# Causal masks of the transposed scores as products on TensorE, fill first in the work order, GpSimd's long work behind it

## The edit

GpSimd's select goes. Where a pair of key tiles lies on the diagonal, one bf16 product of the identity with a mask of zeros and -3e38 is added to both tiles of a head's transposed scores in PSUM, before the exponential: 64 products of 128 columns in all. The mask comes with the parameters and is cast by VectorE once. The scheduler puts the fill's units ahead. GpSimd subtracts the weights' rounded halves (w_rests), and forms the deviations for the residual, only once all of x1_normal is done. The key operand is set by ScalarE instead of GpSimd, the weights' DMAs wait for both parameter loads, and the second parameter load for the first chunk of x. The warm-up products read a tile of their own. FILLED is 0, so that no filler product is put in. Estimated durations in work_order change as well.

```diff
 WARM_UP = 16
+FILLED = 0.0
+FILL_FIRST = 25.0
...
-    pool("consts", 0, 2.5)
-    for n in range(2 * NG + 1):
+    pool("consts", 0, 2.6)
+    for n in range(NC):
         pool("clears", n, 0.9)
+    pool("ones", 0, 0.8, ("clears", NC - 1))
+    for n in range(NG):
+        act("keys_set", n, 1.05, *if_(n == 0, ("consts", 0)))
     for c in range(NC):
-        sp("x_loaded", c, 0.45, 3.3)
...
-        pool("w_rests", n, 0.68, ("w_heads", n // 4 * 2 + n % 2))
+        pool("w_rests", n, 0.68, ("w_heads", n // 4 * 2 + n % 2), *if_(n == 0, ("x1_normal", NC - 1)))
     for h in range(2):
-        pool("x1_deviation", h, 0.98, ("x1_variance", 2 * h + 1))
+        pool("x1_deviation", h, 0.98, ("x1_variance", 2 * h + 1), ("x1_normal", NC - 1))
...
-        for s, (mm, i) in enumerate(SELECTS):
-            if mm == m:
-                pool("select", s, 0.68, ("exponential", m * HG + i + SELECT_HEADS - 1))
-        pe("context", m, HG * sum(max(0.08, w / 1900) for w in widths) / 1.0, ("exponential", m * HG + HG - 1),
-           *if_(CAUSAL[m], ("select", CAUSAL_UNTIL[m] * HG // SELECT_HEADS - 1)),
+        pe("context", m, 0.1 + HG * sum(w / 2250 for w in widths), ("exponential", m * HG + HG - 1),
...
+    fill = {"x_stats", "x_moments", "x_variance", "x_root", "x_normal", "x_bias", "turn", "turned", "forms", "values",
+            "squares", "values_out", "square_sum", "features", "coeff", "mix", "mix_out", "x1", "x1_stats", "x1_moments",
+            "x1_variance", "x1_root", "x1_normal", "turn1", "turned1", "qk", "v", "heads", "v_out", "rests", "rows"}
...
-            chosen.append(min(((at, u) for at, u in some if at <= first + 0.05), key=lambda x: -far[x[1]]))
+            chosen.append(min(((at, u) for at, u in some if at <= first + 0.05), key=lambda x: -far[x[1]] - FILL_FIRST * (x[1][0] in fill)))
...
                     if c == NC - 1:
+                        sp.wait_ge(sem("mix_params_loaded"), 16)
+                        sp.wait_ge(sem("later_params_loaded"), 16)
                         for n, w in enumerate((w1, w2)):
                             sp.dma_start(w_s[n][:, :, :], w).then_inc(w_in[n], 16)
...
                 def clears(n):
-                    if n < NG:
-                        g_.memset(kop[:, n, :], -1.0).then_inc(sem("clears"), 1)
-                    elif n < 2 * NG:
-                        at = chunk(n - NG)
-                        g_.memset(vop[:, at, :, :], 0.0).then_inc(sem("clears"), 1)
-                    else:
-                        pool.wait_ge(sem("clears"), 2 * NG)
-                        g_.memset(vop[:, :, :, HD:HD + 1], 1.0).then_inc(sem("clears"), 1)
-                        for e in range(EXPERTS):
-                            g_.memset(rank[:, e:e + 1], float(EXPERTS - e))
-                        g_.memset(table_seed[:, :], 0.0)
-                        g_.memset(euler[:, :], math.e).then_inc(sem("rank_made"), 1)
+                    g_.memset(vop[:, chunk(n), :, :], 0.0).then_inc(sem("clears"), 1)
+                def ones(_):
+                    for e in range(EXPERTS):
+                        g_.memset(rank[:, e:e + 1], float(EXPERTS - e))
+                    g_.memset(table_seed[:, :], 0.0)
+                    g_.memset(euler[:, :], math.e).then_inc(sem("rank_made"), 1)
+                    pool.wait_ge(sem("clears"), NC)
+                    g_.memset(vop[:, :, :, HD:HD + 1], 1.0).then_inc(sem("ones"), 1)
...
                     pool.wait_ge(sem("w_heads"), n // 4 * 2 + which + 1)
+                    if n == 0:
+                        pool.wait_ge(sem("x1_normal"), SEQ // P)
                     g_.tensor_tensor(w_rest[which][:, e, :].bitcast(F32R), w_s[which][:, e, :], w_head[which][:, e, :],
                                      ALU.subtract).then_inc(sem("w_rests"), 1)
...
                     at = slice(h * TQ, (h + 1) * TQ)
                     pool.wait_ge(sem("x1_variance"), 4 * (h + 1))
+                    pool.wait_ge(sem("x1_normal"), SEQ // P)
                     g_.tensor_tensor(rstd1[:, at], ve1[:, at], power[:, :], ALU.pow).then_inc(sem("x1_deviation"), 1)
...
-                def select(s):
-
-                    m, i = SELECTS[s]
-                    c, j = PAIRS[m]
-                    first = tile_of(c, j)[1]
-                    pool.wait_ge(sem("exponential"), m * HG + i + SELECT_HEADS)
-                    d = probs_of(m)[:, i:i + SELECT_HEADS, :].rearrange("p h (s q) -> p (h s) q", q=first)[:, :, 0:BLOCK]
-                    own_keys = d[0:BLOCK]
-                    g_.affine_select(out=own_keys, in_=own_keys, compare_op=ALU.is_ge, fill=0.0, base=0,
-                                     pattern=[[0, 2 * SELECT_HEADS], [1, BLOCK]], channel_multiplier=-1)\
-                        .then_inc(sem("triangle"), 1)
-                    pool.wait_ge(sem("triangle"), s + 1)
-                    g_.tensor_scalar(d, d, seen, None, ALU.min).then_inc(sem("select"), 1)
...
+                def mask_cast(_):
+                    dve.wait_ge(sem("later_params_loaded"), 16)
+                    v.tensor_copy(unseen[:, :, :], unseen_f.unsqueeze(1).to_broadcast([P, 2, BLOCK]))\
+                        .then_inc(sem("mask_cast"), 1)
...
                 a.dma_start(mix_s[:, :], mix_params).then_inc(sem("mix_params_loaded"), 16)
+                act.wait_ge(x_in[0], 16)
                 a.dma_start(hidden_s[:, SEQ - W:], later_params).then_inc(sem("later_params_loaded"), 16)
+                def keys_set(g):
+                    if g == 0:
+                        act.wait_ge(sem("consts_made"), 1)
+                    a.mul(kop[:, g, :].bitcast(F32R), power[:, 0:1].to_broadcast([P, SEQ]), 2.0).then_inc(sem("keys_set"), 1)
...
-                                         start=True, stop=True)
+                                         start=jj == j or not CAUSAL[m], stop=not CAUSAL[m])
                         at += w
+                    if CAUSAL[m]:
+                        if e == 0:
+                            pe.wait_ge(sem("mask_cast"), 1)
+                        first = tile_of(c, j)[1]
+                        d = exp_b[e % EXP_BANKS][:, 0:2 * first].rearrange("p (s q) -> p s q", s=2)[:, :, 0:BLOCK]
+                        last = t_.matmul(d, identb[:, :], unseen[:, :, :], start=False, stop=True)
                     last.then_inc(sem("exponents"), 1)
...
                     pe.wait_ge(sem("exponential"), HG * (m + 1))
-                    if CAUSAL[m]:
-                        pe.wait_ge(sem("select"), CAUSAL_UNTIL[m] * HG // SELECT_HEADS)
...
-        seen = np.where(np.arange(P) < BLOCK * (1 + side), SEEN, 0.0).astype(np.float32)[:, None]
+        unseen = np.zeros((2, BLOCK, BLOCK), np.float32)
+        unseen[0] = later_keys.T
+        unseen[1] = 0.0 if side else MASKED
         in_maps.append({**shared, "x": whole(own_first.reshape(NT, P, D).transpose(1, 0, 2)),
```

More of the change, by code:

```diff
@@ L21 @@
 MASKED = -3.0e38
-SEEN = 3.0e38
 BLOCK = 64
@@ L67 @@
 CAUSAL = [j * BLOCK >= CONTEXTS[c][1] * HALF for c, j in PAIRS]
-CAUSAL_UNTIL = [sum(CAUSAL[:m + 1]) for m in range(len(PAIRS))]
-SELECT_HEADS = 2
-SELECTS = [(m, i) for m in range(len(PAIRS)) if CAUSAL[m] for i in range(0, HG, SELECT_HEADS)]
 NB = 3
@@ L109, in work_order @@
     if_ = lambda test, *names: names if test else ()
-    pool("consts", 0, 2.5)
-    for n in range(2 * NG + 1):
+    pool("consts", 0, 2.6)
+    for n in range(NC):
         pool("clears", n, 0.9)
+    pool("ones", 0, 0.8, ("clears", NC - 1))
+    for n in range(NG):
+        act("keys_set", n, 1.05, *if_(n == 0, ("consts", 0)))
     for c in range(NC):
-        sp("x_loaded", c, 0.45, 3.3)
+        sp("x_loaded", c, 0.45, 3.6 + 0.5 * c)
         dve("x_stats", c, 0.41, ("x_loaded", c))
@@ L142, in work_order @@
         act("heads", c, 0.45, ("qk", c))
-        act("v_out", c, 0.27, ("v", c), *if_(c == 0, ("clears", 2 * NG)))
+        act("v_out", c, 0.27, ("v", c), *if_(c == 0, ("ones", 0)))
         dve("rests", c, 0.55, ("heads", c))
-        sp("rows", c, 2.8, 2.6, ("heads", c), ("rests", c), *if_(c == 0, ("clears", NG - 1)))
+        if c == 0:
+            dve("mask_cast", c, 0.2, ("rests", c))
+        sp("rows", c, 2.8, 2.6, ("heads", c), ("rests", c), *if_(c == 0, ("keys_set", NG - 1)))
     for n in range(EXPERTS):
@@ L157, in work_order @@
         w = min(BANK, W * (t + 1) - at)
-        pe("scores", n, 0.03 + w / 2200, ("rows", t),
+        pe("scores", n, 0.04 + w / 4500, ("rows", t),
            (("turned", NC - 1), ("squares", NC - 1), ("values_out", NC - 1))[n] if n < MAX_BANKS else
@@ L174, in work_order @@
             e = m * HG + i
-            pe("exponents", e, sum(max(0.12, w / 2200) for w in widths), ("max_placed", c),
+            pe("exponents", e, 0.05 + sum(widths) / 3600 + (0.1 if CAUSAL[m] else 0.0), ("max_placed", c),
                (("mix", NC - 1), ("x1", NC - 1))[e] if e < EXP_BANKS else ("exponential", e - EXP_BANKS))
@@ L228, in work_order @@
         h = m // EXPERTS
```

(61 more changed lines are left out.)

## The program it belongs to

```python
x = x + linear_mix(layernorm(x))            # q, k, v, features exp(-q^2/2), coeff = sum(q*k) per head, @ Wo
h = layernorm(x) * ln1_scale + ln1_shift    # 4 x 1024 rows of 128
q, k, v = heads(h @ wq), heads(h @ wk), heads(h @ wv)        # 16 heads of 8
scores = einsum('bqhd,bkhd->bhqk', q, k)
scores = where(arange(t)[:, None] < arange(t)[None, :], -inf, scores)   # causal
x = x + ctx(softmax(scores / sqrt(8)), v) @ wo + bo
h = layernorm(x) * ln2_scale + ln2_shift
w = softmax over the top 2 of h @ gate_w, 8 experts
x = x + (x + sum_e w_e * ((silu(h @ w1[e]) * (h @ w2[e])) @ w3[e]))
```

## Baseline

| | |
|---|---|
| time, median of 3 runs | 202.6 us (202.3 to 205.01) |
| the profiled execution | 203.84 us, span of its slowest core 202.1 us |
| TensorE matmul busy | 168.6 us, 83% |
| VectorE, ScalarE, GpSimd busy | 120.7, 86.4, 95.3 us |
| chain that ended last | PE 68%, DVE 10%, ACT 6%, POOL 6%, issue 4%, DMA 4% |
| spans of the cores, granted clock | 193.5 to 202.1 us, 0.795 to 0.755 |

### Its profile

How to read it: one execution, slowest core, us unless ns; L and a number is a source line. 1 busy time by engine, 2 the same in 40 slices (tenths; PEclk the granted TensorE clock), 3 DMA queues, 4 the chain that set the end, 5 groups by cost and what they waited for, 6 DMA issues and landing times.

```text
span 202.1 us, 3618 instructions; the slowest of 8 cores (193.5 to 202.1 us)
## 1 busy us (share of the span) xinstructions
PE 168.6 (83%) x1152; PEld 120.3 (60%) x1152; DVE 120.7 (60%) x435; ACT 86.4 (43%) x211; POOL 95.3 (47%) x151
## 2 busy tenths in 40 slices
PE   7248984059999998999997998999999886599994
PEld 2035863036546765556465564767677575499993
DVE  5372789948977756575745874773212214575564
ACT  2004686120014654445453552758758723523330
POOL 8189258999102996770027120852671752310000
PEclk9965899555555575557575557999999969859999
DMA  5993003400003400000000000000000000000000
GB/s 112 295 323 154 0 12 124 139 18 0 0 21 114 130 28 5 0 5 0 2 3 2 0 1 5 2 0 3 2 0 3 0 2 3 0 0 26 5 0 26
DMA packets 6690, 7.90 MB, mean 39 GB/s; under 512 B 784, under 2 KB 6032, under 8 KB 6288
## 3 DMA queue, kind: packets, MB, share of 16 engines
q1 hardware_dynamic: 6384, 6.88, 10.8%
q10 hardware_dynamic: 288, 0.79, 1.8%
HBM read 4.46 MB, written 0.26 MB: 23 GB/s over the span
## 4 chain that ended last, share of the span: by engine, by line
PE 68%; DVE 10%; ACT 6%; POOL 6%; issue 4%; DMA 4%; SPq 1%; DVEq 0%; ACTq 0%; POOLq 0%
PE ps L1199 14%; PE ps L1136 12%; PE ps L1115 12%; PE ps L1083 10%; PE ps L1221 8%; DVE shared L687 5%; DMA xs<-x 4%; POOL probs L584 3%; ACT probs L947 3%; PE ps L1019 2%; POOL probs L580 1%; PE ps L1020 1%; PE ps L1146 1%; PE ps L1066 1%; DVE unread L709 1%
## 5 line engine op out<-in xcount | busy, mean ns | idle before, releaser
L709 DVE CUSTOM_DVE_ANT_0 unread<-ps,hidden_s 128x512 bf16<-128x512 f32 (+1 forms) x96 | 53.7, 597 | 23.5 <-PE ps L1083 23.0
L947 ACT ACTIVATE probs<-ps 128x448 f32<-128x448 f32 (+2 forms) x96 | 43.2, 490 | 19.1 <-PE ps L1115 18.3
L1083 PE MATMUL ps<-kop,qop 32*128 32x512 f32 (+1 forms) x96 | 41.0, 626 | 0.8 <-DVE rowmax L709 0.4
L1115 PE MATMUL ps<-qop,kop 32*128 32x256 f32 (+3 forms) x192 | 37.2, 372 | 3.3 <-ACT probs L947 2.9
L1115 PEld LDWEIGHTS ps<-qop,kop 32*128 32x128 f32 x192 | 26.6, 239 | 16.2 <-ACT probs L947 10.5
L584 POOL TENSOR_SCALAR probs<-probs,hidden_s 128x256 f32<-128x256 f32 x32 | 29.5, 921 | 3.2
L1136 PE MATMUL ps<-probs,vop 128*32 128x256 f32 (+3 forms) x384 | 27.8, 437 | 2.0 <-POOL probs L584 1.2
L580 POOL TENSOR_SCALAR_AFFINE_SELECT probs<-probs 64x256 f32<-64x256 f32 x32 | 13.1, 409 | 34.0 <-ACT probs L947 33.7
L1083 PEld LDWEIGHTS ps<-kop,qop 32*128 32x128 f32 x96 | 20.8, 265 | 7.7 <-DVE rowmax L709 5.3
L1199 PE MATMUL ps<-h_head,w_head 128*128 128x256 f32 x64 | 22.0, 344 | 0.7 <-DVE shared L848 0.6
L601 POOL TENSOR_TENSOR hid<-shared 128x256 f32<-128x256 f32 x16 | 11.7, 730 | 23.1 <-DVE shared L848 23.1
(11 more groups left out here) (126 smaller groups left out, 245.4 us busy)
## 6 DMA issues: line engine op xcount, KB each, us to landing
w_s<-w SPq DMA_DIRECT2D x3, 1024.0 KB, 12.7
kop<-kparts SPq DMA_DIRECT2D x12, 128.0 KB, 2.1
qop<-qparts SPq DMA_DIRECT2D x12, 64.0 KB, 1.9
xs<-x SPq DMA_DIRECT2D x4, 128.0 KB, 7.1
hidden_s<-later_params ACTq DMA_DIRECT2D x1, 452.5 KB, 8.0
mix_s<-mix_params ACTq DMA_DIRECT2D x1, 323.5 KB, 6.0
yo<-y SPq DMA_DIRECT2D x4, 64.0 KB, 2.1
xyo<-xy SPq DMA_DIRECT2D x4, 64.0 KB, 2.1
```

Source lines behind the costliest of these rows:

```text
L709: v.tensor_tensor_reduce(out=unread[n % 2][:, 0:end - at], in0=max_b[n % MAX_BANKS][:, 0:end - at], in1=hidden[:, SEQ - W * (t + 1) + at:S ...
L947: a.activation(probs_of(m)[:, i, 0:WIDTH[m]], exp_b[e % EXP_BANKS][:, 0:WIDTH[m]], ACT.Exp, scale=SCALE)\
L1083: t_.matmul(max_b[n % MAX_BANKS][:, 0:end - at], head_rows(qop, g, i, slice(t * P, (t + 1) * P)), head_rows(kop, g, i, slice(at, end)), st ...
L1115: last = t_.matmul(exp_b[e % EXP_BANKS][:, at:at + w], head_rows(kop, g, i, slice(jj * P, (jj + 1) * P)), head_rows(qop, g, i, slice(h * H ...
```

## On the chip

Change in run time: +6.3%.

The changed kernel takes 216.87 us (median of 4, 215.48 to 217.45) beside 203.45 us of the kernel before in the same comparison: a ratio of 1.0631, 95% interval 1.0534 to 1.0728. It is slower by 6%, where 190 us was forecast, with a range of 182 to 197 us. Its profiled cores span 209.0 to 213.7 us.

What follows compares the result with a forecast made beforehand. It took the pipeline fill to bound the kernel up to about 44 us, then a nearly always busy TensorE. 202.6 - 8 - 2 - 4 + 5 = 193.6 us, less some 4 us by the clock: 190 us, range 182 to 197.

Steps and rivals of the forecast that it cites:

- The fill: Up to about 44 us: weight subtractions start behind the last normalised rows instead of slowing VectorE, giving back about 8 us.
- 2 us elsewhere: First input chunks no longer share queues with 3 MB of weights, and clears move from GpSimd to ScalarE: 2 us.
- The selects: Causal selects leave GpSimd, where two lines held 9.3 us of the chain: 4 us gained, mostly from 128 us on.
- The masks: 64 mask products added on TensorE, the limit there: 5 to 10 us of work, part hidden, counted as 5 us.
- The clock: TensorE reaches the scores at full speed, with full-width masks between 32-row products; a tenth of 76 half-clock us saves some 4.
- The way to a slower end: Masks cost 10 us, exponential delays 6 us, late weights and subtractions take back the fill's 8 us: near 207 us.
- one more product ahead of each exponential: Each group's mask product comes before its exponential; in the slower case a further 0.1 us each, 6 us over 64.

## Afterwards

### Why the prediction was wrong

The main cause: the 64 mask products on TensorE use all 128 rows of the array, and stand between products that use 32 rows each and had been running side by side. Each mask starts only about when the products before it end, and the 32-row product behind it waits 0.22 us at the half clock. The change took 216.87 us; without the masks it took 188.08 us, with the same masks cut to the 32 rows of their head 192.55 us. So the masks cost 28.8 us, of which 24.3 us go with their height.

- **The fill, right in cause, a little high in size.** It was to give back 8 us from a VectorE stretch of 9.43 us beside GpSimd's weight subtractions, and 2 us elsewhere. The same operations now take 0.6 us a pair, and with fill, transfers and order alone, the selects left on GpSimd, the kernel took 194.18 us beside 202.55 us, 8.4 us less of the 10 us. In that kernel the transposed scores began 12.1 us earlier and ended 7.0 us earlier; what lost 5 us between is open.
- **The selects, a little low.** Their removal was put at 4 us. With them the kernel took 194.18 us, with neither selects nor masks 188.08 us: 6.1 us.
- **The masks, the step that failed.** They were priced at 5 us net and cost 28.8 us. The price came from the columns of a warm-up product: 0.08 us each, up to double at the half clock, part of it hidden. Two things were off. From the start of a mask to the 32-row product behind it, 0.22 us pass at the half clock (82.47 to 82.69 us in the trace) and 0.16 us at the full one, so 64 take up to 14 us. More important, the price of a product was taken as its own time on a full engine, while 32-row products there overlap. With two heads' tiles, their masks and three score products, 32-row masks needed 1.27 us from first start to the next group, full-height ones 1.95 us. The 192 transposed score products fill 35.5 us of TensorE without masks, 35.1 us with 32-row masks and 48.3 us with full-height ones, at nearly the same duration of one (384 to 388 ns). The trace of the kernel before showed the overlap: its transposed and plain score products, 0.48 and 0.79 us long by the timeline, start 0.01 us apart (80.58 and 80.59 us).
- **The clock, wrong.** It was to give 4 us, since TensorE would come to the scores at full speed and the masks are full width. It did come to them at a granted clock of 1.00 (the first score product starts at 33.6 us), but the clock fell to 0.59 from 40 to 42 us and to 0.50 from 42 us on, before the first mask at 51.1 us and with TensorE busy for 3.5 of the 4 us ahead of the fall. It was 0.50 from 60 to 100 us (0.59 before in the same windows), 0.52 from 120 to 140 us, where the kernel before had 0.90, and the mean of the slowest core fell from 0.755 to 0.728. So 44 of the 64 masks ran before 140 us, nearly all of them at the half clock. The full clock would not have saved the prediction: the other 20 masks ran at 1.00, and two heads with their masks took 1.12 us there beside 0.48 us with 32-row masks. At that 0.32 us each, 64 masks would cost some 20 us by their height, an estimate from this one place.
- **The way to a slower end, named but too small.** The prediction's strongest way to end slower had masks of 10 us and 6 us of delay to the exponentials, and the fill lost again: 207 us, in a case that got 0.02 of the chances. Put into the prediction's own sum, these terms give 202.6 - 2 - 4 + 10 + 6 = 212.6 us and not 207. The fill was not lost, and one more product ahead of each exponential costs no more than the 4.5 us of the 32-row masks. The loss came by a mechanism that it did not hold, so that 212.6 us lie near the result is no merit of it.

By the sum of measured parts: 202.55 - 8.4 (fill) - 6.1 (selects) + 28.8 (masks) = 216.9 us. These parts come from differences of runs, so that they close is no test of its own; the masks put alone into the kernel before are one. They gave 228.4 us, 25.9 us more even with the selects gone.

The Trainium skill, TensorEngine Tiling (Array Packing), section Key Properties, says that tiles of the array load weights and multiply in parallel, and that changing the tiling mode drains TensorE. By that rule each mask among 32-row products would bring a drain on either side. The trace agrees: a full-height mask starts 0.06 to 0.08 us before the listed end (ends are modelled) of the 32-row products ahead of it in 62 of 64 places, and a product of 32 rows or 32 columns follows it after 0.15 us or more, one on the whole array after 0.03 to 0.07 us at the full clock, while two 32-row masks start 0.07 us ahead of a 512-column product (78.50 and 78.57 us). The Trainium skill, TensorE: Matmul & The Clock Gate, Part 3, section The mechanism, adds that products start and end in program order, and weight loads run beside products only on other row groups. In the trace the weight load of a full-height mask starts at 82.47 us, 0.07 us before the listed end of the pair ahead of it, that of a 32-row mask at 78.50 us, 0.18 us before. These are the places of one kernel, and no run keeps the height and takes away the change of tiling alone. Which share of the 24.3 us is the mask's weight load on all rows and which the product was not separated: the run with 32-row masks cut both.

### What to carry to other kernels

Before a product is added to a stretch of small-row products, see whether those overlap: if starts in the timeline lie far closer than durations, the price of a full-height product is its own time plus the overlap that it ends. The product's own row shows only the first (17.0 us of busy time here); TensorE's busy time as a whole shows both (195.1 us with the masks, 166.2 us without). Work taken from an engine that has slack (GpSimd, here worth 6.1 us) is badly paid with work on the engine that is full (28.8 us). Where a change has several parts, run each part alone: here a gain of 4% was buried under one loss. Whether masks gathered behind one another, or put next to other full-height products, would be cheap was not tried.

### What the runs showed of the hardware that was not expected

- A bf16 product of 128 columns costs by its height where its neighbours use 32 rows: 64 of them added 4.5 us at 32 rows and 28.8 us at 128 rows, with the same columns, and nearly the same listed mean duration (280 ns and 266 ns).
- What follows it matters. At the full clock a product on the whole array started 0.03 to 0.07 us behind a full-height mask, one on 32 rows or 32 columns 0.15 us or more.
- Full-height products between 32-row ones did not raise the granted clock: with 24 masks among the scores from 60 to 100 us it was 0.50, with TensorE busy for 20.00 and 19.75 us of each 20.
- Four VectorE operations that took 9.43 us beside GpSimd's two-input operations, the weight subtractions above all, took 0.6 us a pair without them.
